# An edge filter's first softplus kept in two parts, and its steps spread over more turns

## The edit

Where a filter's first softplus was the larger of a logarithm and a straight line, taken by DVE into `s1`, there are now two tiles: `excess`, the part of the input over 18, by one more pass of ScalarE, and the logarithm `a1`. TensorE multiplies both by `v2_sb` and adds them up in the same bank; `larger1` is gone. `a1`, `a2` and `excess` have three buffers each. The steps of a filter stand at other turns: basis, first product, first softplus, second product, second softplus and `finish` are spread over more blocks. The first block whose filter is made in this stage is 9 instead of 7. GpSimd's gathers of an even block also wait for the second product of a filter five turns before.

```diff
-ODD0 = 7
+ODD0 = 9
...
+                    nc.vector.tensor_scalar(c1_over[:], c1_sb[:], -SOFT_MAX, None, ALU.add)
...
             def all_blocks(engine, body, last=NB + 2):
-                for r in range(U):
-                    body(Edge(r), "both")
-                with engine.Fori(1, FIRST_ALL - 2) as i:
+                for b in range(2 * U):
+                    body(Edge(b), "both")
+                with engine.Fori(2, FIRST_ALL - 2) as i:
...
-                        if b % 2:
-                            load_dist(filter_at(Edge(b), 1).plus(R))
-                        elif b >= U:
-                            load_ef(filter_at(Edge(b), 0))
+                        if b % 2 == 0:
+                            load_dist(Filt(b // 2 + R))
+                            if b >= 2 * (R + 1):
+                                load_ef(Filt(b // 2 - 1))
...
+                        if b % 2 == 0 and 0 <= b // 2 - 5 < ND:
+                            pool.wait_ge(s_z24, b // 2 - 5 + 1 + R)
                         for c in range(C4):
                             pool.indirect_dma_start(out=hgat[:, r, c, :], out_offset=None, in_=x1_d,
...
                     def soft1(f):
                             act.wait_ge(s_z14, f.value(1, 1))
-                            act.wait_ge(s_s14, f.value(1, R))
-                            nc.scalar.activation(a1[:], ps1[f.third()][:], ACT.Relu, bias=c1_turned[:], scale=-1.0
+                            act.wait_ge(s_z24, f.value(1, 1))
+                            l = a1[:, f.third()]
+                            nc.scalar.activation(excess[:, f.third()], ps1[f.third()][:], ACT.Relu, bias=c1_over[:]
+                                                 ).then_inc(s_x14, 1)
+                            nc.scalar.activation(l, ps1[f.third()][:], ACT.Relu, bias=c1_turned[:], scale=-1.0
                                                  ).then_inc(s_r1, 1)
...
                     def soft2(f):
-                            act.wait_ge(s_z24, f.value(1, 2))
-                            act.wait_ge(s_g4, f.value(1, R))
+                            act.wait_ge(s_z24, f.value(1, R + 1))
+                            act.wait_ge(s_g4, f.value(1, 1))
...
                     def body(b, stage):
                         if stage == "both" and b.c % 2 == 0:
-                            basis_of(filter_at(b, 0))
+                            soft1(filter_at(b, 0))
+                            basis_of(filter_at(b, 0).plus(2))
                         if stage == "both" and b.c % 2:
-                            soft2(filter_at(b, 3))
-                            soft1(filter_at(b, 1))
+                            soft2(filter_at(b, 1).plus(-2))
...
                     def z1(f):
                             pe.wait_ge(s_bas4, f.value(1, 1))
-                            pe.wait_ge(s_s14, f.value(1, 1))
+                            pe.wait_ge(s_x14, f.value(1, 1))
+                            pe.wait_ge(s_r1, f.value(1, 1))
...
                     def z2(f):
-                            pe.wait_ge(s_s14, f.value(1, R + 1))
+                            pe.wait_ge(s_l14, f.value(1, 1))
+                            pe.wait_ge(s_x14, f.value(1, R + 1))
                             pe.wait_ge(s_g4, f.value(1, 1))
                             nc.tensor.matmul(ps2[f.third()][:], one[:], c2_all[0:1, :], start=True, stop=False)
-                            for c in range(C4):
-                                last = nc.tensor.matmul(ps2[f.third()][:, c * D:(c + 1) * D], s1[:, c * P:(c + 1) * P],
-                                                        v2_sb[:], start=False, stop=c == C4 - 1)
+                            for part in (excess, a1):
+                                for c in range(C4):
+                                    last = nc.tensor.matmul(ps2[f.third()][:, c * D:(c + 1) * D],
+                                                            part[:, f.third(), c * P:(c + 1) * P], v2_sb[:],
+                                                            start=False, stop=part is a1 and c == C4 - 1)
...
                     def body(b, stage):
                         if b.c % 2 == 0:
-                            z1(filter_at(b, 0))
-                            z2(filter_at(b, 2))
+                            z1(filter_at(b, 0).plus(1))
+                            z2(filter_at(b, 0).plus(-1))
...
-                    def larger1(f):
-                        if f.exists():
-                            dve.wait_ge(s_l14, f.value(1, 1))
-                            dve.wait_ge(s_z24, f.value(1, 1))
-                            nc.vector.scalar_tensor_tensor(s1[:], ps1[f.third()][:], c1_less[:], a1[:], ALU.add, ALU.max
-                                                           ).then_inc(s_s14, 1)
...
                     def body(b, stage):
                         products(b.plus(1), stage)
-                        if stage == "both" and b.c % 2 == 0:
-                            larger1(filter_at(b, 2))
                         run_on(b)
                         if stage == "both" and b.c % 2:
-                            finish(filter_at(b, 5))
+                            finish(filter_at(b, 1).plus(-R))
```

More of the change, by code:

```diff
@@ L101, in gnn @@
         c1_sb, c1_less, c1_turned = sb("c1_sb", [D, 1]), sb("c1_less", [D, 1]), sb("c1_turned", [D, 1])
+        c1_over = sb("c1_over", [D, 1])
         c2_all = sb("c2_all", [P, BLK])
@@ L1205, in gnn @@
             ef4 = sbt("ef4", [P, R, BLK])
-            s1, a1, a2, gt = (sbt(n, [P, BLK]) for n in ("s14", "a14", "a24", "gt4"))
+            gt, excess = sbt("gt4", [P, BLK]), sbt("excess4", [P, R, BLK])
+            a1, a2 = sbt("a14", [P, R, BLK]), sbt("a24", [P, R, BLK])
             fa, fb, fixed = sbt("fa", [P, D]), sbt("fb", [P, D]), sbt("fixed", [P, D])
@@ L1211, in gnn @@
                 "s_masks_in", "s_edge_products", "s_factor_ready", "s_row_ready", "s_block_run"))
-            s_sq4, s_bas4, s_z14, s_r1, s_e14, s_l14, s_s14 = (sem(n) for n in (
-                "s_squared4", "s_basis4", "s_z14", "s_r1", "s_e14", "s_l14", "s_s14"))
+            s_sq4, s_bas4, s_z14, s_r1, s_e14, s_l14, s_x14 = (sem(n) for n in (
+                "s_squared4", "s_basis4", "s_z14", "s_r1", "s_e14", "s_l14", "s_excess14"))
             s_z24, s_one, s_r2, s_e24, s_l24, s_g4, s_fin = (sem(n) for n in (
@@ L1399, in soft1 @@
+                            nc.scalar.activation(l, ps1[f.third()][:], ACT.Relu, bias=c1_turned[:], scale=-1.0
                                                  ).then_inc(s_r1, 1)
-                            act.wait_ge(s_r1, f.value(1, 1))
-                            nc.scalar.activation(a1[:], a1[:], ACT.Exp, bias=soft_max[:], scale=-1.0).then_inc(s_e14, 1)
+                            act.wait_ge(s_r1, f.value(1, R + 1))
+                            nc.scalar.activation(l, l, ACT.Exp, bias=soft_max[:], scale=-1.0).then_inc(s_e14, 1)
@@ L1402, in soft1 @@
                             act.wait_ge(s_e14, f.value(1, 1))
-                            nc.scalar.activation(a1[:], a1[:], ACT.Ln, bias=halves[:], scale=0.5).then_inc(s_l14, 1)
+                            nc.scalar.activation(l, l, ACT.Ln, bias=halves[:], scale=0.5).then_inc(s_l14, 1)
                     def soft2(f):
                         if f.exists():
-                            act.wait_ge(s_z24, f.value(1, 2))
-                            act.wait_ge(s_g4, f.value(1, R))
-                            nc.scalar.activation(a2[:], ps2[f.third()][:], ACT.Relu, bias=soft_max[:], scale=-1.0
+                            act.wait_ge(s_z24, f.value(1, R + 1))
@@ L1410, in soft2 @@
+                            act.wait_ge(s_g4, f.value(1, 1))
+                            l = a2[:, f.third()]
+                            nc.scalar.activation(l, ps2[f.third()][:], ACT.Relu, bias=soft_max[:], scale=-1.0
                                                  ).then_inc(s_r2, 1)
                             act.wait_ge(s_r2, f.value(1, 1))
-                            nc.scalar.activation(a2[:], a2[:], ACT.Exp, bias=soft_max[:], scale=-1.0).then_inc(s_e24, 1)
+                            nc.scalar.activation(l, l, ACT.Exp, bias=soft_max[:], scale=-1.0).then_inc(s_e24, 1)
@@ L1413, in soft2 @@
                             act.wait_ge(s_e24, f.value(1, 1))
-                            nc.scalar.activation(a2[:], a2[:], ACT.Ln, bias=halves[:], scale=0.5).then_inc(s_l24, 1)
+                            nc.scalar.activation(l, l, ACT.Ln, bias=halves[:], scale=0.5).then_inc(s_l24, 1)
                     nc.scalar.preload_act_table_set("natural_log_exp_and_others")
@@ L1419, in _ @@
                     copy_masks(Edge(0))
+                    basis_of(Filt(0))
+                    basis_of(Filt(1))
                     def body(b, stage):
@@ L1442, in z2 @@
                         if f.exists():
-                            pe.wait_ge(s_s14, f.value(1, R + 1))
+                            pe.wait_ge(s_l14, f.value(1, 1))
```

(20 more changed lines are left out.)

## What the kernel has to compute

```python
def ssp(x):
    return jax.nn.softplus(x) - LN2
bf = jnp.exp(coeff * (dist[:, None] - centers[None, :]) ** 2)
bf = ssp(bf @ W1 + b1)
bf = ssp(bf @ W2 + b2)
cut = jnp.where(dist < R_MAX, 0.5 * (jnp.cos(jnp.pi * dist / R_MAX) + 1.0), 0.0)
msg = h[src] * edge_feat * bf * cut[:, None]
agg = jax.ops.segment_prod(msg, dst, num_segments=n_nodes)
out = ssp(agg @ W3 + b3)
```

## Where the time went without the edit

| | |
|---|---|
| time, median of 3 runs | 5291.71 us (5290.69 to 5293.44) |
| profiled execution's own time | 5291.69 us |
| its span | 5289.9 us |
| granted TensorE clock, mean of the span | 0.745 |
| TensorE (PE) busy | 3707.6 us, 70% |
| DVE busy | 3548.0 us, 67% |
| ScalarE (ACT) busy | 2398.2 us, 45% |
| GpSimd (POOL) busy | 1919.0 us, 36% |

### One profiled run, no edit

The page is one execution under the profiler, slowest core; times in us unless marked ns, Lnnn a source line. Parts: engine busy times, 40 slices in busy tenths (PEclk is TensorE's granted clock), DMA queues, the critical chain, the costliest instruction groups (busy, mean ns, idle before and its releaser), DMA issues. The chain is left out here.

```text
span 5289.9 us, 67666 instructions
## 1 busy us (share of the span) xinstructions
PE 3707.6 (70%) x20550; PEld 2075.8 (39%) x20550; DVE 3548.0 (67%) x6351; ACT 2398.2 (45%) x3984; POOL 1919.0 (36%) x1883
## 2 busy tenths in 40 slices
PE   4888886999999999999999355555555555555202
PEld 3777774455555555545554122222222222222102
DVE  7999996555555555555552677777777777777765
ACT  3666664455444455444440344444444444444103
POOL 5222003001000000100001676666666666666775
PEclk7888887999999999999999555555555555555555
DMA  3333334788888888888886555555555455555552
GB/s 114 135 133 131 127 127 154 227 268 263 260 265 262 270 260 263 269 272 269 270 265 185 164 159 153 153 153 154 155 154 154 153 154 155 154 153 153 161 155 83
DMA packets 679504, 993.32 MB, mean 188 GB/s; under 512 B 71922, under 2 KB 425063, under 8 KB 679351
## 3 DMA queue, kind: packets, MB, share of 16 engines
q1 hardware_dynamic: 588647, 856.58, 51.2%
q0 software_dynamic: 59936, 119.71, 8.2%
q10 hardware_dynamic: 30768, 15.26, 1.0%
HBM read 711.72 MB, written 279.55 MB: 187 GB/s over the span
## 5 line engine op out<-in xcount | busy, mean ns | idle before, releaser
L1361 POOL DMA_INDIRECT hgat<-x_rows,edge_src x1564 | 1512.7, 967 | 760.5 <-issue 417.8
L952 PE MATMUL bank<-gran,hp 128*128 128x490 bf16 x7056 | 1528.5, 373 | 37.0 <-DVE hp L1086 37.0
L1438 PE MATMUL bank<-dist,v_sb 128*128 128x512 f32 x336 | 348.5, 1141 | 1006.2 <-ACT dist L1392 1006.2
L952 PEld LDWEIGHTS bank<-gran,hp 128*128 128x128 bf16 x7056 | 678.4, 96 | 804.8 <-DVE hp L1086 39.3
L805 POOL DMA_INDIRECT x_sb<-h_rows,last_i x147 | 144.3, 982 | 1830.2 <-DMA h_rows<-h_out 1759.3
L594 PE MATMUL bank<-hi_hot,lo_hot 128*128 128x49 bf16 x7840 | 573.5, 219 | 94.9 <-DVE hi_hot L430 93.0
L594 PEld LDWEIGHTS bank<-hi_hot,lo_hot 128*128 128x128 bf16 x7840 | 545.5, 155 | 216.9 <-issue 69.8
L1409 ACT ACTIVATE a<-bank,soft_max 128x512 f32<-128x512 f32 x168 | 115.5, 687 | 1064.1 <-DVE gt L1510 1010.5
L1493 DVE TENSOR_SCALAR factor<-rows_e,m_same,m_first 128x128 f32<-128x128 f32 x1564 | 567.7, 363 | 42.6
L535 ACT CAST stage<-bank 128x490 bf16<-128x490 f32 x784 | 451.8, 576 | 304.3 <-PE bank L594 296.6
L1013 DVE TENSOR_SCALAR t<-bank,c_sb 128x512 f32<-128x512 f32 x223 | 167.3, 750 | 593.4 <-PE bank L927 593.4
(11 more groups left out here) (229 smaller groups left out, 4668.8 us busy)
## 6 DMA issues: line engine op xcount, KB each, us to landing
gran<-step_counts SPq DMA_DIRECT2D x336, 857.5 KB, 5.0
dist<-weight_by_step SPq DMA_DIRECT2D x391, 256.0 KB, 4.1
running_products<-rows_e SPq DMA_DIRECT2D x391, 256.0 KB, 3.5
step_counts<-stage SPq DMA_DIRECT2D x112, 857.5 KB, 3.6
edge_filter_times_attr<-g_out SPq DMA_DIRECT2D x223, 256.0 KB, 4.8
efl<-edge_filter_times_attr SPq DMA_DIRECT2D x223, 256.0 KB, 3.9
ef<-in_edge_attr SPq DMA_DIRECT2D x223, 224.0 KB
ef<-in_edge_attr SPq DMA_DIRECT2D x168, 256.0 KB, 2.9
```

Of the source, the lines that this page charges most:

```text
L952: last = nc.tensor.matmul(y, hp[:, 7 * g + i, part, :], gran[:, g, :, i * IS:(i + 1) * IS], start=first, stop=last_)
L1361: pool.indirect_dma_start(out=hgat[:, r, c, :], out_offset=None, in_=x1_d, in_offset=bass.IndirectOffsetOnAxis(ap=edge_src[:, b, c:c + 1], ...
L1438: nc.tensor.matmul(ps1[f.third()][:], v1_sb[:], dist[:, f.third()], start=True, stop=True).then_inc(s_z14, 1)
```

## Measured

Run time went down by 4.7%.

The changed kernel takes 5043.0 us (median of 8 runs, 5039.48 to 5049.04) where the kernel before took 5291.4 us (8 runs, 5288.41 to 5293.9): a ratio of 0.9531, 95% interval 0.9521 to 0.9541, 248 us less. The profiled execution took 5042.67 us, with a span of 5040.9 us and a granted clock of 0.817 in the mean.

A forecast was written before the change was run, and what follows sets the result against it. GpSimd's eight gathers were to bound each pair at 10.2 us instead of 11.94; 168 pairs save 292 us, about 6 us come back, so 5291.7 - 286 = about 5005 us, range 4970 to 5090 us.

The forecast's parts named there:

- The change takes the step of 0.751 us away, and with it the wait.: In each pair of blocks, DVE's larger-of step (0.751 us) and its 2.84 us wait for ScalarE's logarithm both go.
- GpSimd as the new bound: In pairs where filters are made, GpSimd's eight gathers take 10.1 us and bound the pair; 10.2 us allowed for denser transfers.
- The others under it: Per pair, DVE at 7.7 us, TensorE at 8.3 us (granted 0.50) and ScalarE at about 6.1 us don't bound.
- 292 us saved less 6: The stage's 168 pairs save 1.74 us each, 292 us; one more earlier filter and longer run-up give back about 6 us.
- The other way to the other side: Hold and deeper order couple gathers to TensorE and back: 12.1 us a pair, 5325 us; slower given 0.07.

## Review

### Why the prediction was right, and where its reason was not

The prediction was 5005 us, between 4970 and 5090; it was measured at 5043.0 us. Direction, size and the new bound came as forecast. The reason given for it was half wrong, and the time came out because the two halves of the change were forecast together.

The main cause of the 248 us is the order of the steps, with the buffers that it needs. Before, by the timeline, TensorE and ScalarE worked in turns: 6.1 us of products while ScalarE stood, then 5.8 us of activations while TensorE stood, 11.9 us for a pair of blocks. TensorE's next first product stood in its list ahead of the second product of the filter before and needed the basis that ScalarE made last in its turn; ScalarE's second softplus needed that second product. Afterwards each step stands a turn or more behind what feeds it, both engines work at once, and GpSimd's eight gathers bound the pair at 10.30 us. With the new order alone, VectorE's larger-of step put back, the kernel took 5074.31 us: 218.6 of the 248 us. With the softplus in two parts, both multiplied by TensorE, but the old order, it took 5628.56 us (one run), 336 us more than before. Order and buffers weren't tried apart, but for those of the second softplus, told below.

Point by point:

- *"The change takes the step of 0.751 us away, and with it the wait."* This is the step whose reason failed. VectorE's 2.84 us a pair before the larger-of step were a wait for ScalarE, which was itself held in its turns with TensorE; the wait came with the order and not with the step. With the step kept and the order changed, no idle time stood before it (0.0 us in 800), and with the step gone and the order kept, VectorE waited 301.1 us of 800 for ScalarE at another place. The prediction named the new places of the steps in the same sentence, and so got the right time for the two together; judged by its first half, the old order without the step would have been forecast faster, and with the split softplus in its place it was slower. Half of the ring could be read beforehand: in the profile of the kernel before by lines, TensorE's first product had 393.4 of 800 us of idle time, ended by ScalarE's basis, and the busy times of the two engines, 6.1 and 5.5 us a pair, nearly add up to the 11.94 us. The other half only the timeline shows, for ScalarE's idle time, 419.8 us, was put down to a step of VectorE that, in the turn read there, ended 0.08 us after TensorE's second product.
- *A second ring.* ScalarE also waited for VectorE to give back the only buffer of the second softplus. With three buffers there and nothing else, the old order took 5264.75 us instead of 5292.94 us. So opening this second ring alone brought 28 / 168 = 0.17 us a pair, though the profile put all of ScalarE's wait down to it.
- *GpSimd as the new bound, 10.1 us a pair and 10.2 us with denser transfers.* Right: it took 10.30 us and its idle time is hardly more than the 0.30 us between gathers (1.5 us in 800 were waits). With one gather in eight left out the time fell by 207 us more.
- *The others under it.* VectorE was forecast at 7.7 us and measured 447.12 / 600 x 10.30 = 7.7; ScalarE 6.1 and 355.36 / 600 x 10.30 = 6.1 (it has eight wide passes a filter before and nine after, where nine and ten were counted; the sum hardly changes by that); TensorE 8.3 at a granted clock of 0.50 and 388.92 / 600 x 10.30 = 6.7, because the clock was 0.66 in the mean there. The clock is not the cause: with the order alone it was 0.57 to 0.60, with one more step of VectorE 0.66, and these kernels took 5074 and 5073 us; and with the order alone GpSimd made 77 gathers in 100 us at a clock of 0.52 and 78 at 0.66.
- *292 us saved less 6.* Measured 248. 168 x (11.94 - 10.30) are 276 us. Read from the two timelines, the stretch from the first gather to the last filter's `gt` took 269.4 us less. Against that stand 19.5 us for a head start that the sum left out: before, GpSimd ran 19 to 24 gathers ahead of VectorE from 3500 us on, and 228.8 us passed from the last `gt` to the end of the last gather; afterwards it is ahead by one to seven, and that stretch took 248.3 us. Another 2.8 us are a later first gather (2926.67 us instead of 2923.86), after a stage that makes one more filter. What is left between 276 and 269.4 us wasn't traced.
- *The other way to the other side*, gathers and TensorE coupled into one ring of 12.1 us by the hold (GpSimd's new wait for a second product of TensorE), didn't happen: GpSimd waited 1.5 us of 800 for TensorE, and without the hold the kernel took 5047.92 us.

Taking VectorE's step away brought the last 31 us, and not by the step's own length (168 x 0.75 = 126 us): VectorE had time to spare. The gathers got shorter, 983 ns instead of 1002 in the mean, which is about 25 of the 31 us. With a step of 0.68 us that nobody reads added instead, they were 1008 ns and the time 5073.35 us.

### What to carry to other kernels

Where an engine's idle time is ended by another, and their busy times nearly add up to the period, look in the timeline whether they work in turns: the profile may put the second engine's wait down to a third that ended just after, as it did here. Moving each step one turn or more behind its feeder, with buffers to match, opened the ring here, and taking a step off the third engine, which merely waited on it, didn't. Before costing such a change, write down every ring through the turn with its length, buffers that are given back included, for the second longest limits what opening the first can bring. Where GpSimd's gathers bound a stage, as here, an engine with time to spare need not be free: a step of 0.68 us a pair on VectorE, which nobody waited for, cost 30 us through the gathers' length.

### What the runs showed of the hardware

In these traces a gather's length goes with when it starts against VectorE's wide products of two operands from the on-chip memory. The kernel before and the kernel after, two gathers from the timeline, each with the product that runs beside it:

```profile
4206.82 0.69 DVE L1479 TENSOR_TENSOR prod_e<-hgat,efl 128x512 f32<-128x512 f32 x1
...
4206.91 1.43 POOL L1361 DMA_INDIRECT hgat<-x_rows,edge_src  x1 [0.31 <-issue]
```

```profile
4217.84 0.69 DVE L1495 TENSOR_TENSOR prod_e<-hgat,efl 128x512 f32<-128x512 f32 x1 [1.19 <-DMA hgat<-x_rows,edge_src]
4217.94 1.41 POOL L1366 DMA_INDIRECT hgat<-x_rows,edge_src  x1 [0.30 <-issue]
```

Both start 0.1 us after a 512-wide product and take 1.4 us instead of 0.94. All gathers of 3800 to 4600 us, least, median and longest in ns, before:

```profile
L1361 POOL DMA_INDIRECT hgat<-x_rows,edge_src x536: 939/947/1432, 3800.3 to 4599.9; - x179
```

And after:

```profile
L1366 POOL DMA_INDIRECT hgat<-x_rows,edge_src x622: 940/944/1463, 3799.3 to 4598.7; - x156
```

The median didn't move; the mean of 960 and 983 ns is made by a tail. Counted over 3800 to 4400 us, starts and lengths taken from the timeline: in the kernel after 33 of 467 gathers took over 1.1 us, and every one of the 33 overlapped the 512-wide product of gathered rows and filter, or that of filter and edge attributes; none of the 253 that overlapped no 512-wide step of VectorE did. Gathers that started 0.1 to 0.3 us after the start of such a product took 1.30 us in the mean (20 of them), those that started 0.1 to 0.5 us ahead of it 0.94 us (68). With the larger-of step back on VectorE 60 of 458 were over 1.1 us, with one more step that nobody reads 48 of 459, all of them beside those two products too. Both of these steps read one operand from a matmul bank, and gathers that started inside one were not longer: 42 inside the added step took 0.944 us in the mean, the longest 0.947. What grew is the number that start inside one of the two wide products, 53 of 467 in the kernel after, 84 of 458 with the larger-of step back and 102 of 459 with the added one. So a step of VectorE seems to lengthen gathers by shifting which of them start inside a product; that shift wasn't tried by itself and stays open.

The Trainium skill, page "SBUF — State Buffer", section "Who interferes with whom", states that a VectorE instruction with two inputs from that memory contends with a GpSimd instruction that reads it. The trace agrees, for these gathers read their row numbers from that memory: 1.30 us against 0.94. The same section of the Trainium skill infers, for such products, that the making of descriptors isn't stalled by them. These gathers were lengthened; whether the reading of the row numbers or the making of the descriptors is what waited no run here shows.

TensorE's granted clock rose from 0.50 to 0.66 in the mean of the stage, with the second set of products and fewer stops (0.57 to 0.60 with the new order alone), that is it spent part of its time at 2.4 GHz instead of 1.2; in this stage, which GpSimd bounds, that bought nothing that these runs show.
